# Shared feed-forward rows deferred by three halves, with filler products and reordered preparation work

**Trace summary.** One profiled execution on the slowest core, in us unless ns is written; L12 is line 12 of the kernel. 1 busy time (PEld: TensorE's weight loads), 2 busy tenths in 40 slices (PEclk: granted clock), 3 DMA queues, 4 the chain that ended last, 5 costly groups with the idle time before them and its releaser, 6 DMA issues. The chain is left out here.

```text
span 992.2 us, 17522 instructions
## 1 busy us (share of the span) xinstructions
PE 859.0 (87%) x5054; PEld 720.9 (73%) x5054; DVE 629.1 (63%) x1800; ACT 405.1 (41%) x1110; POOL 369.4 (37%) x395
## 2 busy tenths in 40 slices
PE   0775999982989989999988999980999999999995
PEld 0443767752735679999667888860999999999994
DVE  5774888886988847776657888866333434333331
ACT  1532222312856556666343555411334343433431
POOL 7575000000012667764245354005343444434331
PEclk9998555565989999999978999995899999999998
DMA  8002232141631136557336664147111111111100
GB/s 246 10 22 70 56 63 50 41 76 40 267 138 55 58 102 184 182 171 153 111 106 224 215 222 140 31 176 262 33 44 35 39 39 34 45 34 43 35 23 16
DMA packets 62047, 96.42 MB, mean 97 GB/s; under 512 B 18719, under 2 KB 50144, under 8 KB 60506
## 3 DMA queue, kind: packets, MB, share of 16 engines
q1 hardware_dynamic: 37431, 53.22, 17.0%
q0 software_dynamic: 10688, 29.27, 10.5%
q10 hardware_dynamic: 13840, 12.86, 4.1%
HBM read 63.82 MB, written 28.66 MB: 93 GB/s over the span
## 5 line engine op out<-in xcount | busy, mean ns | idle before, releaser
L2250 PEld LDWEIGHTS f_bank<-small,ctx_sb 128*128 128x128 f32 x1248 | 148.3, 195 | 4.0 <-issue 2.2
L2250 PE MATMUL f_bank<-small,ctx_sb 128*128 128x128 f32 x1248 | 148.7, 279 | 1.6 <-ACT small L2186 1.6
L2265 PE MATMUL f_bank<-l_w,ctx_sb 128*128 x624 | 141.0, 379 | 0.0
L2265 PEld LDWEIGHTS f_bank<-l_w,ctx_sb 128*128 128x128 f32 x624 | 115.7, 190 | 14.0
L2353 DVE TENSOR_TENSOR xres<-f_bank,f_b 128x256 f32<-128x256 f32 x39 | 16.6, 424 | 169.0 <-PE f_bank L2265 169.0
L2186 ACT ACTIVATE small<-f_bank,f_lgb 128x128 f32<-128x128 f32 x78 | 31.4, 453 | 166.3 <-PE f_bank L2238 166.3
L2140 POOL DMA_INDIRECT out<-xres,f_row_out x39 | 39.2, 1004 | 156.2 <-DVE xres L2356 156.2
L1573 POOL DMA_INDIRECT rows<-ys,slot x64 | 63.8, 997 | 88.0 <-DVE xres L1793 45.8
L1224 PEld LDWEIGHTS banks<-l_w 128*128 128x128 f32 x640 | 76.2, 196 | 1.0
L1224 PE MATMUL banks<-l_w 128*128 128x128 f32 x640 | 76.4, 279 | 0.0
L971 POOL DMA_INDIRECT rows<-xn,e_gidx x56 | 56.0, 999 | 20.8 <-issue 14.8
(11 more groups left out here) (371 smaller groups left out, 1860.7 us busy)
## 6 DMA issues: line engine op xcount, KB each, us to landing
l_w<-in_l_w SPq DMA_DIRECT2D x13, 1024.0 KB, 9.8
ys<-arena SPq DMA_DIRECT2D x20, 512.0 KB
xres<-in_x SPq DMA_DIRECT2D x4, 1024.0 KB, 9.7
l_w<-in_w ACTq DMA_DIRECT2D x1, 4096.0 KB, 13.9
xn<-rows SPq DMA_DIRECT2D x8, 512.0 KB, 3.0
xr<-xres SPq DMA_DIRECT2D x8, 512.0 KB, 3.6
l_w<-in_l_w SPq DMA_DIRECT2D x1, 3072.0 KB, 9.5
l_w<-in_w ACTq DMA_DIRECT2D x1, 2048.0 KB, 18.4
```

Of the source, the lines that this page charges most:

```text
L2250: ins = pe.matmul(bank[4 * u + f // 4][:, (f % 4) * P:(f % 4 + 1) * P], w1_now[:, kb, f * P:(f + 1) * P], xT[u][:, kb, :], start=(kb == 0) ...
L2265: ins = pe.matmul(bank[4 * u + RES][:, 0:D], hT[u][:, f, :], flat2(flat2b(w2[:, f:f + 1, bass.ds(e, 1), :])), start=(f == 0), stop=(f == F ...
```

**Timings so far.**

| what | value |
|---|---|
| median of 3 runs | 989.54 us |
| the profiled execution's own time | 993.95 us |
| its span | 992.2 us |
| TensorE (PE) busy | 859.0 us, 87% |
| VectorE (DVE) busy | 629.1 us, 63% |
| ScalarE (ACT) busy | 405.1 us, 41% |
| GpSimd (POOL) busy | 369.4 us, 37% |
| granted TensorE clock, mean | 0.896 of full |

**Task.**

```python
# layer 0, feed-forward: xf is the normalised x, 4096 rows of 256
scores = softmax(xf @ gate_w.T)                 # 16 experts, the best 2 of the best groups
h1 = einsum('td,edi->tei', xf, We1) + be1
h3 = einsum('td,edi->tei', xf, We3) + be3
y  = combine of (silu(h1) * h3) @ We2 + be2      # routed experts
z  = silu(xf @ ws1 + bs1) * (xf @ ws3 + bs3) @ ws2 + bs2   # shared feed-forward
x  = x + y + z
# layer 1, attention to the context, 16 batches of 256 rows against 77
Sim = ...; A = softmax(Sim, 2); hq_hat = A @ ctx; hcq = feats @ W_qv + b_qv
x  = x + hcq
# layer 1, feed-forward: 8 experts, one for each row
assign = argmax(x @ centroids.T); alpha = sigmoid(best)
h  = relu(layernorm(x) @ w1[e].T + b1[e])
x  = alpha * (x + h @ w2[e].T + b2[e]) + (1 - alpha) * x
```

**Change tried.** The products of rows of the shared feed-forward are issued three halves after the products of units (it was two). The units' products of one half use the banks of PSUM that the counts had, the last rows alternate between two banks, and rows are transposed one batch further ahead. The loads of the routed experts' weights are issued later by ScalarE. The products for choosing experts stand at other places. The first group's tiles of the routed experts are awaited and worked one by one. Products that nothing reads are added on TensorE at the end of the alignment phase, ahead of the routed phase and in the preparation of the last mixture (`keep_busy`). In the attention the deferred rows of the second group move to the start of the phase. In the last mixture the bias rows of the second layer (`b2`) are loaded later under a semaphore of their own, and one addition and one reciprocal for the side values move ahead.

```diff
@@ -703,6 +703,11 @@
                     ins.then_inc(s_rp, 1)
+            pe.wait_ge(s_ve, 3 * B)
+            pe.wait_ge(s_bt, 4 + C - 9)
+            for _ in range(4):
+                pe.matmul(dps[0][:, :], ident, cst[:, 0:2 * S], start=True, stop=True)
             for i in range(2):
@@ -894,7 +899,19 @@
     bank = [k["banks"][:, u, :] for u in range(8)]
-    turned_ps, index_ps, h_ps, z_ps = bank[0], bank[2], bank[3:7], bank[7]
+    turned_ps, index_ps = bank[0], bank[2]
+    def h_banks(m):
+        first = 1 if m == 2 else 3 if m == 0 or m > 1 and m % 2 else 5
+        return bank[first:first + 2]
+    LAG, Z_LAST = 3, 2 * NF - 3
+    def z_bank(j):
+        return bank[0] if j >= Z_LAST and (j - Z_LAST) % 2 == 0 else bank[7]
     ex_ps, lot_ps = bank[3:7], (bank[2], bank[7])
@@ -910,12 +927,13 @@
     lot = [b * len(LOTS) // B for b in range(B)]
-    TURNED = ((2,), (3,), (4,), (5,), (6,), (7, 8), (9,), (10, 11), (12,), (13, 14), (15,))
+    TURNED = ((3,), (4,), (5,), (6,), (7,), (8, 9), (10,), (11, 12), (13,), (14, 15))
     s_e, s_idx = sem("e_e"), sem("e_idx")
...
     x_in = [k["sem"](f"e_x_in{v}") for v in range(RING)]
+    x_first = [k["sem"](f"e_x_first{u}") for u in range(U0)]
     y_out, s_yo = k["y_out"], k["s_yo"]
@@ -969,7 +987,8 @@
                 pool.indirect_dma_start(out=ring[n % RING][:, u, :], out_offset=None, in_=xn_dram,
-                                        in_offset=bass.IndirectOffsetOnAxis(ap=gidx[:, t:t + 1], axis=0)).then_inc(x_in[n % RING], 16)
+                                        in_offset=bass.IndirectOffsetOnAxis(ap=gidx[:, t:t + 1], axis=0)
+                                        ).then_inc(x_in[n % RING] if n else x_first[u], 16)
     def scalar(act):
@@ -1004,13 +1023,7 @@
                      turned_ps[:, :].rearrange("p (k n) -> p k n", k=KD)).then_inc(s_xT, 1)
-        for b in range(10):
-            marks(b)
-        act.dma_start(w13[:, :, :, :], a["w13"]).then_inc(w_in[3], 16)
-        act.dma_start(w2[:, :, :], a["w2"]).then_inc(w_in[3], 16)
-        act.dma_start(b2[:, :, :].rearrange("p e n -> p (e n)"),
-                      a["L0_ffn_be2"].rearrange("e n -> (e n)").partition_broadcast(P)).then_inc(w_in[4], 16)
-        for b in range(10, 12):
+        for b in range(12):
             marks(b)
@@ -1022,7 +1035,14 @@
         turned_out(1)
+        normal(3)
+        turned_out(2)
+        act.dma_start(w13[:, :, :, :], a["w13"]).then_inc(w_in[3], 16)
+        act.dma_start(w2[:, :, :], a["w2"]).then_inc(w_in[3], 16)
+        act.dma_start(b2[:, :, :].rearrange("p e n -> p (e n)"),
+                      a["L0_ffn_be2"].rearrange("e n -> (e n)").partition_broadcast(P)).then_inc(w_in[4], 16)
         root(1)
+        turned_out(3)
         act.wait_ge(s_max, 1)
@@ -1032,29 +1052,31 @@
                 act.wait_ge(s_gsh, 2 * (g - 1) + i + 1)
-            act.activation(ssh[i], h_ps[2 * i][:, :], ACT.Silu, bias=bs13[:, 0, i:i + 1]).then_inc(s_si, 1)
+            act.activation(ssh[i], h_banks(2 * g + i)[0][:, :], ACT.Silu, bias=bs13[:, 0, i:i + 1]).then_inc(s_si, 1)
             act.wait_ge(s_h1, g * 4 + 2 * i + 2)
-            act.activation(gsh[g % 2][i], h_ps[2 * i + 1][:, :], ACT.Identity, bias=bs13[:, 1, i:i + 1]).then_inc(s_si, 1)
-        def shared_out(g, q):
-            act.wait_ge(s_zp, g * 2 + q + 1)
-            act.copy(xT[:, g, q * 512:(q + 1) * 512], z_ps[:, :]).then_inc(s_z, 1)
-        for g in range(NF):
-            for i in range(KD):
-                n = 2 * g + i
-                turns = TURNED[n] if n < len(TURNED) else ()
-                hidden(g, i)
+            if g >= 2:
+                act.wait_ge(s_zp, 2 * g - 2)
+            act.activation(gsh[g % 2][i], h_banks(2 * g + i)[1][:, :], ACT.Identity, bias=bs13[:, 1, i:i + 1]).then_inc(s_si, 1)
+        def shared_out(j):
+            act.wait_ge(s_zp, j + 1)
+            act.copy(xT[:, j // 2, j % 2 * 512:(j % 2 + 1) * 512], z_bank(j)[:, :]).then_inc(s_z, 1)
+        for n in range(2 * NF):
+            turns = TURNED[n] if n < len(TURNED) else ()
+            hidden(n // 2, n % 2)
+            if n:
                 for b in turns[:1]:
                     turned_out(b)
-                if g:
-                    shared_out(g - 1, i)
-                for b in turns[1:]:
-                    turned_out(b)
-                for b in TURNED[n + 1] if n + 1 < len(TURNED) else ():
-                    normal(b)
-        for q in range(2):
-            shared_out(NF - 1, q)
+            if n >= LAG:
+                shared_out(n - LAG)
+            for b in turns[1:]:
+                turned_out(b)
+            for b in TURNED[n + 1] if n + 1 < len(TURNED) else ():
+                normal(b)
+        for j in range(2 * NF - LAG, 2 * NF):
+            shared_out(j)
         def turned_in(n):
@@ -1119,41 +1141,50 @@
             ins.then_inc(s_tp, 1)
+        pe.matmul(bank[1][:, :], ident, cst[:, 0:512], start=True, stop=True)
         for b in range(14):
...
         turn(1)
+        turn(2)
         pe.wait_ge(s_add, B)
...
         def hidden(g, i):
+            m = 2 * g + i
             pe.wait_ge(s_xT, 2 * g + 2)
             for j, w in enumerate((ws1, ws3)):
-                if g:
-                    pe.wait_ge(s_si, (g - 1) * 4 + 2 * i + j + 1)
+                if m >= 3:
+                    pe.wait_ge(s_si, 2 * (m - 3 if m <= 4 else m - 2) + j + 1)
                 for kb in range(KD):
-                    ins = pe.matmul(h_ps[2 * i + j][:, :], w[:, kb, i * P:(i + 1) * P], xT4[:, g, kb, :],
+                    ins = pe.matmul(h_banks(m)[j][:, :], w[:, kb, i * P:(i + 1) * P], xT4[:, g, kb, :],
                                     start=(kb == 0), stop=(kb == KD - 1))
...
         def shared_rows(g, q2):
+            n = 2 * g + q2
             pe.wait_ge(s_gsh, 2 * g + 2)
-            if g * 2 + q2:
-                pe.wait_ge(s_z, g * 2 + q2)
+            if n == 0:
+                pe.wait_ge(s_scored, 1)
+            elif n == Z_LAST:
+                pe.wait_ge(s_xT, B)
             else:
-                pe.wait_ge(s_scored, 1)
+                pe.wait_ge(s_z, n if n < Z_LAST else n - 1)
             for q in (2 * q2, 2 * q2 + 1):
                 for i in range(KD):
-                    ins = pe.matmul(z_ps[:, (q % 2) * D:(q % 2 + 1) * D], gsh[g % 2][i][:, q * P:(q + 1) * P], ws2[:, i, :],
+                    ins = pe.matmul(z_bank(n)[:, (q % 2) * D:(q % 2 + 1) * D], gsh[g % 2][i][:, q * P:(q + 1) * P], ws2[:, i, :],
                                     start=(i == 0), stop=(i == KD - 1))
...
             pe.wait_ge(s_mask, 1)
+            pe.wait_ge(s_si, 6)
             pe.matmul(rank_ps[:, :], cst[:, C_TRI:C_TRI + P], mask.rearrange("p t e -> p (t e)"), start=True, stop=True)
@@ -1171,8 +1202,8 @@
             pe.matmul(word_ps, r["tile"][0:NTL0, :], cst[0:NTL0, C_SEL:C_SEL + NTL0 // U0], start=True, stop=True).then_inc(s_word, 1)
-        hidden_then = {(3, 1): (words, 0), (4, 0): (2,), (4, 1): (4,), (5, 0): (6,)}
-        rows_then = {(1, 0): (counts,), (2, 1): (1,), (3, 0): (3,), (3, 1): (5,), (4, 0): (7,)}
+        hidden_then = {(4, 1): (1,), (5, 0): (3, 4), (5, 1): (6,)}
+        rows_then = {(1, 0): (counts,), (2, 1): (words, 0), (3, 0): (2,), (3, 1): (5,), (4, 0): (7,)}
         def small_products(then):
@@ -1185,36 +1216,38 @@
             small_products(rows_then.get((g, i), ()))
-        for g in range(NF):
-            for i in range(KD):
-                n = 2 * g + i
-                turns = TURNED[n] if n < len(TURNED) else ()
-                hidden(g, i)
-                small_products(hidden_then.get((g, i), ()))
-                for b in turns[:1]:
-                    turn(b)
-                if g:
-                    rows_and(g - 1, i)
-                for b in turns[1:]:
-                    turn(b)
-        for q in range(2):
-            rows_and(NF - 1, q)
+        for n in range(2 * NF):
+            turns = TURNED[n] if n < len(TURNED) else ()
+            hidden(n // 2, n % 2)
+            small_products(hidden_then.get((n // 2, n % 2), ()))
+            for b in turns[:1]:
+                turn(b)
+            if n >= LAG:
+                rows_and((n - LAG) // 2, (n - LAG) % 2)
+            for b in turns[1:]:
+                turn(b)
+        for n in range(2 * NF - LAG, 2 * NF):
+            rows_and(n // 2, n % 2)
         pe.wait_ge(w_in[3], 48)
...
         pe.wait_ge(s_slot, 2)
-        def turn_in(n):
-            pe.wait_ge(x_in[n % RING], 16 * U0 * (n // RING + 1))
-            for u in range(U0):
+        def turn_in(n, tiles=range(U0)):
+            if n:
+                pe.wait_ge(x_in[n % RING], 16 * U0 * (n // RING + (n % RING > 0)))
+            for u in tiles:
+                if n == 0:
+                    pe.wait_ge(x_first[u], 16)
                 if n >= 2:
...
                 ins.then_inc(s_xt, 1)
-        def h13(n):
-            for u in range(U0):
+        def h13(n, tiles=range(U0)):
```

(53 more changed lines are left out.)

**After the run.** Faster: a run takes 0.62% less time than it did.

The changed kernel takes 984.96 us (median of 5 runs, 983.34 to 985.37) against 989.84 us before on the same chip: a ratio of 0.9938, 95% interval 0.9924 to 0.9952. That is 4.9 us, and 12.5 us were forecast; the time lies above the range. A later series of runs, where the kernel before took 992.87 us (median of 11), gave 983.92 us (median of 7) and a ratio of 0.9899 (0.9865 to 0.9933). The two profiled executions differ by more, 992.2 us to 983.1 us, but second profiles gave 990.4 us before and 987.3 us after, so single profiles differ by 2 to 4 us.

A forecast was written before the change was run, and what follows sets the result against it. TensorE's order and clock were taken to set the end, with waits and half-clock restarts at phase edges. Gains of 2, 4.5, 0.5, 3.5 and 3 us sum to 13.5 us, less 1 us: 977 us, between 971 and 983.5 us.

The forecast's parts named there:

- The shared feed-forward: Between expansion and routed experts: shorter waits for ScalarE's rows and an earlier first gather give 4.5 us, a warmer clock 0.5 us.
- The small terms ahead of the late wait: Shared feed-forward: the 3.97 us wait shrinks by about 0.7 us, the 0.97 us wait goes, the 6.77 us product group stays cold.
- The first gather: End of shared feed-forward: earlier last inversion and sooner last GpSimd product start it near 348 instead of 351.18 us.
- The expansion: Its start: filler warms some of four cold products (2.08 us, 1.11 warm), three weight loads leave ScalarE's queue; 2 us.
- the side that would make the kernel slower: Filler occupies TensorE, later counts hold the gathers, moved load delays first experts: about 994 us; slower by over 0.2%: 0.02.
- The attention: Deferred rows, 3.70 us of TensorE, move into a wait at the phase's start; 3.5 us with the second half.
- The last mixture: Side values and their gather leave 1.2 us sooner, filler warms the first 32 products (6.69 against about 4 us); 3 us.
- The 1 us that was taken off for gains lost again in later waits: Whole kernel: 1 us subtracted from the 13.5 us sum of gains, as lost again in later waits.

**Why the prediction was too low.**

The direction was right, and the size was not: 977 us were forecast with a range up to 983.5 us, and 984.96 us were measured, 4.9 us won where 12.5 us were expected.

- **The shared feed-forward was to give 5 us, and it cost 2 to 3 us.** This step failed, and it is the main cause of the outcome. The forecast counted the three late weight loads only as work that leaves ScalarE's queue and, at worst, as a delay of the first experts; it asked nowhere which other transfer they would meet. They carry 8 MB, and the first was issued 0.2 us ahead of a 512 KB store of normalised rows. That store took 24.0 us instead of 3.2 us, ScalarE could not refill the ring slot until 295.4 us, and TensorE sat idle for 5.09 us and then ran the next two groups at a granted clock of 0.58. The changed order wants that slot near 289 us, one batch sooner than before; with the order of before and the loads moved alone the slot was wanted near 300 us and the kernel took 0.9983 of its time (0.9962 to 1.0003). With the loads held until the store had landed, the wait and the slow clock behind it were gone (6.85 us less at that place), the stage took 82.4 us instead of 86.2 us, and the kernel 980.23 us against 983.92 us in the same series of runs. With the loads back at their old place the stage took 81.0 us. The Trainium skill, "DMA: Bandwidth & Descriptors", section "Issuing engines are not separate DMA queues", says that transfers begun by different engines run on the same 16 DMA engines and interleave. By that, the forecast had to look at what else moves in these 24 us, and the trace agrees that a store issued by another engine is not kept apart from the loads: 24.0 us beside them, 2.9 us without them.
- **What this stage gives with nothing disturbed is not shown.** It took 84.0 and 83.0 us before, and 82.4 and 81.0 us in the two kernels without the late store, 0.6 to 3.0 us won. But each of these two had a harm of its own: the first wait for ScalarE's rows was 5.49 and 5.29 us instead of 3.45 us, as the gate held ScalarE or the loads held the first two stores. An estimate from the traces: 86.0 us less the 6.85 us is 79.2 us, 4 to 5 us less than before and near the 5 us forecast. The small terms ahead of the late wait came near or better: the first wait went from 3.97 to 3.45 us (0.7 us less were forecast), that of 0.97 us went as forecast, and the product group of 6.77 us, forecast to stay as cold, took 5.29 us.
- **The first gather was forecast near 348 us, and it started at 353.43 us**, 2.3 us later than before. 6.85 us of delay from the late store lie ahead of it. The forecast also took GpSimd's last product as what the gather waits for; the gather now waited 2.58 us more for VectorE's index, whose counts stood at 311.57 instead of 304.88 us. With the counts issued a half earlier that wait was 1.69 us, and the way from the last shared rows to the first routed output rows was 10.2 us, against 9.8 us as changed and 9.9 us before, so nothing came of it. Taking the first tiles singly and alternating two banks took away the waits they were counted for (two of 0.77 us, one of 2.41 us), but tiles then arrive one by one, with waits of 0.31, 0.84 and 1.28 us.
- **The expansion was to give 2 us.** From the small transpose at its start it gave 2.6 to 3.8 us (28.2 us after, 30.8 and 32.0 us before), and the filler took 1.3 us back: four products of 512 columns run 6.29 us at a granted clock of 0.58, and the small transpose behind them started at 242.71 us with its data there at 241.40 us. In the other traces with this filler the transpose was held for 0.2 to 1.6 us. The gain was priced low and the cost was left out; that filler can hold real work was named only on the side that would make the kernel slower. This was read from the traces; the filler was not taken out in a run.
- **The attention was to give 3.5 us, and it gave 1.5 to 4.7 us** up to its first output product (30.5 and 30.1 us before, 25.8 and 28.6 us after), and 0.3 to 0.8 us more behind it. The deferred rows did go into the wait at the start, which was 4.37 us before and 1.01 us after. The granted clock behind them differed between the two traces of the changed kernel, 0.79 in the one with 25.8 us and 0.56 in the one with 28.6 us.
- **The last mixture was to give 3 us, and it gave 4.5 to 5.0 us.** 2.0 to 2.2 us of it lie ahead of its first product. The side values no longer end the gather's wait, as forecast, but from the attention's last product the gather starts only 0.7 us sooner. Its landing is 1.5 us faster (2.8 instead of 4.3 us), now that a bias load of 1 MB is no longer issued 0.8 us ahead of it; the forecast had no term for this, and no run moved that load alone. The other 2.5 to 2.8 us lie behind the first product, as the first 32 instructions (16 products) take 3.87 us instead of 6.69 us: the filler had warmed TensorE fully.
- The 1 us that was taken off for gains lost again in later waits was not singled out by any run. The routed experts took 118.3 and 118.4 us after, and 118.3 us before.

Added up from the traces, the steps other than the shared feed-forward give 7 to 13 us against 8.5 us forecast, and the shared feed-forward is 7 to 8 us off, as large as the miss (12.5 less 4.9 is 7.6 us). At the end of the kernel less of it is shown: holding the loads back won 3.7 us, and with them held the kernel took 12.6 us less than the one before in the same series of runs, which is the size that was forecast. What stays open is how the 4.9 us of the first comparison and the 8.95 us of the second (983.92 against 992.87 us) go together; the intervals of their ratios overlap between 0.9924 and 0.9933.

**What to carry to other kernels.**

When a large load is moved, list the small transfers that are issued while it is in flight and ask which buffer each of them frees, and when that buffer is wanted next. A step that makes an engine run further ahead also makes it want its buffers back sooner, and the two changes can cost together what neither costs alone. Filler that is to warm TensorE has to be sized at the slow clock and to end before the real work's data come.

**What the runs showed of the hardware.**

A store of 512 KB took 2.9 to 3.5 us when it was issued 1.3 to 2.7 us ahead of the three loads (8 MB together), and 2.9 to 5.1 us with none of them in flight. It took 11.0 to 14.1 us when it was issued 12 to 15 us behind the first load, and 24.0, 23.7 and 24.1 us when it was issued 0.2 us behind it. In all of these slow cases, of eight traces, it landed 0.2 to 2.2 us behind the last of the loads, whenever it had been issued, and though it was issued from another queue.

The first wait of the shared feed-forward was followed by the same transposes and product group. Together they took 5.6 us behind a wait of 3.45 us, 5.7 us behind 5.29 us and 6.8 us behind 5.49 us, where they take 3.9 us at full clock. A longer wait did not cost more clock in proportion, and the runs don't show why.
